# Reordering the steps of a spectral-mixing kernel: norm chains first in their steps, the real columns one step later, two half products ahead of the last second-layer unit

## The chip, the cores and the metric

The kernel is one launch on the eight cores of one Trainium2 chip. There is no traffic between the cores: each computes its own images. The metric is the device time of the slowest core, in microseconds; three runs of the kernel before are known, and one further execution was profiled.

## The reference, cut to what matters

`x` is 16 images of 32x32 pixels and 384 channels.

```python
x = x + spectral(_gn(x))        # _gn: group norm, 32 groups
x = x + experts(_gn(x))         # 4 gated "up, 3x3, down" experts, top 2 per batch
def spectral(x):
    h = relu(x @ w_pw1) ** 2 * star_scale + star_bias       # 384 -> 768
    f = rfft2(h)                                            # 32 x 17 frequencies
    o1 = relu(f (*) w1 + b1)      # complex, block diagonal, 8 blocks of 96
    o2 = softshrink(o1 (*) w2 + b2, 0.01)
    return (irfft2(o2) + h) @ w_pw2                         # 768 -> 384
```

The gates of all images need the pooled second norm of only four of them per core, and the outputs need two more, so each core runs the spectral part for six images.

## The kernel before, in words

`build` writes one instruction stream for each engine by hand, with semaphores between them. Everything is a loop `iteration(b)` over the six images, b = 0 to 5. Within an iteration TensorE (PE) goes through these stages: the inverse transform of image b-1 (`inverse_cols`, `back`, `inverse_rows`, L712 to L736), the first product `pw1` (L569 to L571), the forward transform `transform` (L580), nine steps u = 0 to 8 of the two layers, and the last product `pw2` (L667 to L669), which works in the spectral domain. An fp32 product is three matmuls: high by high, high by low, low by high parts.

**The steps.** A unit is one pair of blocks and one half of the frequencies; there are 8. Step u computes layer 1 of unit u (`layer1_x` L602, `layer1_y` L612) and layer 2 of unit u-1 (`layer2_x` L632 to L634, then `layer2_y` L645). ScalarE (ACT) applies the relu and takes the high part (L918, L920), GpSimd (POOL) takes the low part `mid_lo` (L1497). VectorE (DVE) reads the four results of a unit from PSUM in `shrunk` (L1081 and L1085, one of each for an item n = 0 to 31; items 4v to 4v+3 belong to unit v) in step v+2 and counts them in `soft_sb`. The last unit, items 28 to 31, is read after the steps. PSUM is tight: layer 2 uses banks 0 to 3 and 5 in turn, so an item's matmuls wait until an earlier item of its bank was read. In steps 1 to 4 some forward transforms are still going on; DVE combines them in `fold` (L1056, L1058) and `fold_even`.

**Pieces and real columns.** The 768 channels are eight blocks of 96 in six tiles of 128, in two sets m = 0, 1. The last block of each set is cut in pieces that SyncE (SP) moves by DMA to the other tiles (`move_last`, L516, six issues per set, three for each half of the frequencies), once the item is in `soft_sb`. When half 0 has landed, `real_columns(b, m)` (L1092 to L1098) repairs the two real columns; then ACT takes high parts (`mixed_hi`, L931) and POOL low parts (`mixed_lo`, L1504) of the tiles, counted in `mix_sb`. In the kernel before, `real_columns(b, 0)` comes in step 5 after `shrunk`, and `real_columns(b, 1)` after item 31.

**The last product.** It has eight output tiles, each of two halves: the sum over set 0 and the sum over set 1, nine matmuls each (`pw2_half`). Seven first halves are issued, then seven second halves, then the eighth tile. Tiles 4 to 7 read frequencies of half 1, the others of half 0. `OUT_ORDER` gives the order of tiles and `pw2_bank` their banks; DVE writes the results out in `pw2_out` (L1105). The third first half and later ones take banks that `shrunk` must have read first:

```python
                    if i >= 2:
                        pe.wait_ge(soft_sb, 4 * UNITS * b + 4 * (UNITS - 1) + i - 2)
```

**The norm chains.** Image b-1's second group norm is worked out in the steps of iteration b: `bn_x1` (L1122, sums over pixels, one of six in each of several steps), `aggregate` (L1136), a small averaging matmul on PE in step 4 (`group_mean`, L555), `within` on DVE (L1141 to L1147, four tiny instructions) in step 5, a second averaging matmul on PE in step 5 between `layer2_x` and `layer2_y`, `variance` (L1151) in step 6, and `rstd` on POOL in step 7. SP loads the next image (`load`, L501) when `bn_x1` is done. Iteration 4 also works out the gates (L1192 to L1236), and iteration 5 the first own image's second norm (`normed_x1`, L1174) and its `conv1` (L770) ahead of the last `layer2_y`.

Of the kernel before, what the change touches and what calls it, by code (L numbers as in the profile page):

```python
# [40 lines left out]
OUT_ORDER = tuple(range(NP2 // 2, NP2)) + tuple(range(NP2 // 2))  # L41
# [134 lines left out]
def build(nc, x, w_pw1, star, mlp1_in, mlp2_in, w_pw2, c1w, c1b, clw, clb, c2, gate_w, gate_b, tables, stencils, out, at):  # L176
    with ExitStack() as ctx:
# [9 lines left out]
        pw2_bank = bank[6:8] + bank[0:4] + bank[5:7]  # L187
# [362 lines left out]
        def _(pe):  # L550
# [108 lines left out]
            def pw2_half(b, j, m):  # L659

                i = OUT_ORDER[j]
                lower = 2 * i + 1 < SPLIT[0][1] // H
                pe.wait_ge(mix_sb, SPLITS * b + HT * (((1, 2), (4, 3))[m][not lower]))
                for k in range(HT * m, HT * (m + 1)):
                    o = pw2_bank[j][:, 0:C]
# [6 lines left out]

            def pw2(b):
                pe.wait_ge(mid_sb, 3 * UNITS * (b + 1))
                if b == 0:
                    pe.wait_ge(w_pw2_sb, 2 * HT)
                    pe.wait_ge(bias2_step, 4)
                if 0 < b < NI - 1:
                    pe.wait_ge(var2, b)
                ahead = 7  # L680
                for i in range(ahead):
                    if b == NI - 1 and i == 2:
                        pe.wait_ge(taps_sb, TAPS)
                    if i >= 2:
                        pe.wait_ge(soft_sb, 4 * UNITS * b + 4 * (UNITS - 1) + i - 2)
                    pw2_half(b, i, 0)
# [3 lines left out]
                for i in range(ahead):  # L690
                    pw2_half(b, i, 1)
                    if b < NI - 1 and i == 0:
                        group_mean(b + 1, mv[:, :, 0], mv1, gm1_ps, small_bank)
                    if b < NI - 1 and i == 2:
                        group_mean(b + 1, around, chain1, gv1_ps, small_bank)
                for i in range(ahead, NP2):
                    pe.wait_ge(pw2_sb, NP2 * b + i - ahead + 1)
                    pw2_half(b, i, 0)
                    pw2_half(b, i, 1)

            def inverse_cols(b, n):

                k, half = cols_at(n)
                if n in (0, 2):
                    pe.wait_ge(pw2_sb, NP2 * b + (NP2 - 2, NP2)[n // 2])
# [93 lines left out]
            def iteration(b):  # L799
# [26 lines left out]
                for u in range(UNITS + 1):  # L826
# [7 lines left out]
                    for group in group_of(u, 1):  # L834
                        transform(b, *group)
                    for i in range(4) if u > 0 else ():
# [49 lines left out]
        def _(act):  # L886
# [87 lines left out]
            def iteration(b):  # L974
# [16 lines left out]
                for u in range(UNITS + 1):  # L991
# [8 lines left out]
                    if u in (6, 7):  # L1000
                        mixed_hi(b, u - 4)
# [7 lines left out]
                act.wait_ge(l2_ps, 4 * UNITS * (b + 1))  # L1009
                mixed_hi(b, UNITS - 1)  # L1010
                mixed_hi(b, UNITS - 2)
# [25 lines left out]
        def _(dve):  # L1037
# [49 lines left out]
            def real_columns(b, m):  # L1087

                dve.wait_ge(pieces_moved[0], MOVED * (2 * b + m + 1))
# [10 lines left out]
            def pw2_out(b, j):  # L1100
# [4 lines left out]
                v.tensor_tensor(spectrum_out[i], pw2_bank[j][:, 0:C], twice_bias[:, i == 0], ALU.add).then_inc(pw2_sb, 1)  # L1105
# [209 lines left out]
            def iteration(b):  # L1315
# [21 lines left out]
                for u in range(UNITS + 1):  # L1337
                    if u >= 2:
# [7 lines left out]
                    if u == 5:  # L1346
# [15 lines left out]
                    if tail:  # L1362
                        if 1 <= u <= 3:
                            bn_x1(b - 1, 2 + u)
                        if u == 3:
                            aggregate(b - 1, bn2, mv2)
                        if u == 5:
                            within(b - 1, gm2_ps, small_bank, step2, chain2)
                        if u == 6:
                            variance(b - 1, gv2_ps, small_bank, var2)  # L1370
                        if u == 7:
# [3 lines left out]
                            else:  # L1375
                                pool_means(b - 1)
                shrunk(b, 4 * (UNITS - 1))
# [8 lines left out]
                real_columns(b, 1)  # L1386
# [87 lines left out]
        def _(pool):  # L1474
# [24 lines left out]
            def mixed_lo(b, v):  # L1499

                before = HT * {2: 0, 3: 1, UNITS - 1: 2, UNITS - 2: 3}[v]
# [13 lines left out]
            def iteration(b):  # L1515
# [14 lines left out]
                for u in range(1, UNITS):  # L1530
# [8 lines left out]
                    if u in (2 + 4, 3 + 4) and u < UNITS:  # L1539
                        mixed_lo(b, u - 4)  # L1540
# [65 lines left out]
```

## Time and profile before

| quantity | value |
|---|---|
| median of three runs | 882.28 us (882.0 to 882.72) |
| the profiled execution, its own time | 878.82 us |
| span of its slowest core (core 2) | 876.6 us; the eight cores 865.1 to 876.6 us |
| granted TensorE clock, mean by core | 0.951 to 0.968 |
| busy share on core 2 | PE 92%, DVE 65%, POOL 43%, ACT 36% |

All rows are of core 2. A granted clock of 1.00 is 2.4 GHz and 0.50 is 1.2 GHz. A PE busy share is taken from modelled ends of pipelined matmuls, so two starts tell more than one duration. In brackets behind an instruction stands how long its engine was idle before it and what released it.

### The profile page before, as it was taken

The page shows a single profiled execution, that of the slowest core. Times are in us where ns is not written, and L with a number is a line of the kernel's source. Part 1 is how long each engine was busy: PE and PEld are TensorE (multiplying, and loading weights), DVE is VectorE, ACT ScalarE, POOL GpSimd, SP SyncE. Part 2 cuts the span into 40 slices and gives each one's busy share as a digit, 9 for nine tenths or more (in the row PEclk, how much of TensorE's full clock was granted, in tenths as well). Part 3 has the DMA queues.
Part 4 walks back from the last instruction along what each step waited for, and adds up shares of the span by engine and source line. Part 5 has one row for each costly group of instructions (what it writes and reads, how often), then busy time and mean ns, then how long its engine had stood idle before and what let it go on. Part 6 is the DMA issues. An engine that isn't in the chain of part 4 may idle for free.

```text
span 876.6 us, 13763 instructions; the slowest of 8 cores (865.1 to 876.6 us)
## 1 busy us (share of the span) xinstructions
PE 807.9 (92%) x5114; PEld 693.1 (79%) x5114; DVE 566.0 (65%) x1442; ACT 316.4 (36%) x639; POOL 374.9 (43%) x551
## 2 busy tenths in 40 slices
PE   0969999999999999989999899999899999788986
PEld 0966769998769998769997669997679997566953
DVE  5474856477857477876377857377877377664364
ACT  2235541434441335432334432334442425332112
POOL 0354665246554246553345453345453346452200
PEclk9996999999979999999999979999999999969978
DMA  9510100200300100300200300200301100300003
GB/s 235 100 63 11 33 7 20 73 7 14 102 10 21 73 7 14 105 18 10 73 10 17 105 7 13 73 14 14 105 14 30 50 14 14 104 1 19 8 1 144
DMA packets 20006, 38.46 MB, mean 44 GB/s; under 512 B 8516, under 2 KB 9604, under 8 KB 19812
## 3 DMA queue, kind: packets, MB, share of 16 engines
q1 hardware_dynamic: 19940, 37.58, 15.4%
q8 instruction: 42, 0.69, 0.3%
q14 instruction: 24, 0.20, 0.1%
HBM read 24.39 MB, written 3.15 MB: 31 GB/s over the span
## 4 chain that ended last, share of the span: by engine, by line
PE 74%; DVE 16%; DMA 4%; issue 1%; ACT 1%; POOL 1%; SPq 1%; DVEq 0%; ACTq 0%
PE bank L602 8%; PE bank L580 6%; PE bank L667 6%; PE bank L569 6%; PE bank L570 6%; PE bank L571 6%; PE bank L668 6%; PE bank L669 6%; PE bank L612 4%; PE bank L712 4%; PE bank L645 3%; PE bank L736 3%; DMA mix_soft<-spec 3%; DVE mix_soft L1085 2%; DVE mix_soft L1081 2%; PE bank L723 2%
## 5 line engine op out<-in xcount | busy, mean ns | idle before, releaser
L1482 POOL TENSOR_TENSOR hid<-hid 128x384 f32<-128x384 f32 x96 | 85.5, 891 | 202.2 <-ACT hid L892 202.2
L1497 POOL TENSOR_TENSOR mid_lo<-mid,mid_hi 128x288 fp32r<-128x288 f32 (+1 forms) x144 | 109.3, 776 | 76.9 <-ACT mid_hi L920 75.4
L1504 POOL TENSOR_TENSOR mix_lo<-mix_soft,mix_hi 128x512 fp32r<-128x512 f32 x72 | 91.1, 1299 | 55.7 <-ACT mix_hi L931 55.7
L602 PE MATMUL bank<-spec,w 96*128 96x288 f32 (+1 forms) x384 | 108.3, 429 | 2.7 <-ACT spec L969 2.7
L569 PE MATMUL bank<-w_pw_hi,xn_hi 128*128 128x384 f32 x288 | 102.2, 355 | 8.2 <-DVE xn_lo L1169 8.2
L667 PE MATMUL bank<-w_pw_hi,mix_hi 128*128 128x384 f32 x288 | 99.7, 346 | 1.6 <-ACT xn_place L952 0.8
L570 PE MATMUL bank<-w_pw_lo,xn_hi 128*128 128x384 f32 x288 | 98.1, 341 | 0.0
L571 PE MATMUL bank<-w_pw_hi,xn_lo 128*128 128x384 f32 x288 | 98.0, 340 | 0.0
L668 PE MATMUL bank<-w_pw_lo,mix_hi 128*128 128x384 f32 x288 | 97.7, 339 | 0.0
L669 PE MATMUL bank<-w_pw_hi,mix_lo 128*128 128x384 f32 x288 | 97.6, 339 | 0.0
L892 ACT ACTIVATE hid<-bank 128x384 f32<-128x384 f32 x96 | 47.1, 491 | 134.5 <-PE bank L571 134.5
L1081 DVE SCALAR_TENSOR_TENSOR mix_soft<-bank,bias,spec 96x288 f32<-96x288 f32 (+1 forms) x144 | 70.2, 488 | 35.8 <-PE bank L645 35.7
L602 PEld LDWEIGHTS bank<-spec,w 96*128 96x128 f32 x384 | 75.0, 205 | 23.2 <-issue 9.3
L580 PE MATMUL bank<-tab,hid 128*128 128x136 f32 x576 | 83.6, 289 | 4.2 <-DVE mix L1058 4.2
L580 PEld LDWEIGHTS bank<-tab,hid 128*128 128x128 f32 x576 | 73.9, 192 | 16.3 <-issue 13.7
L1046 DVE TENSOR_TENSOR hid<-hid 128x384 f32<-128x384 f32 x48 | 27.8, 580 | 89.2 <-POOL hid L1482 89.2
L918 ACT ACTIVATE mid<-bank,bias1x 128x288 f32<-128x288 f32 (+1 forms) x96 | 46.7, 487 | 97.2 <-PE bank L602 96.7
L632 PE MATMUL bank<-mid_hi,w2x_hi 128*96 128x288 f32 (+1 forms) x192 | 63.3, 330 | 13.3 <-DVE spec L1085 8.5
L1085 DVE SCALAR_TENSOR_TENSOR mix_soft<-bank,below_at,mix_soft 96x288 f32<-96x288 f32 (+1 forms) x144 | 71.6, 497 | 5.1
L459 POOL TENSOR_TENSOR spec<-mix 128x136 f32<-128x136 f32 x72 | 34.2, 496 | 77.6 <-DVE mix L1058 77.6
L1056 DVE TENSOR_TENSOR mix<-bank,mix 128x272 f32<-128x272 f32 x72 | 31.4, 437 | 53.9 <-ACT mix L905 53.4
L920 ACT ACTIVATE mid_hi<-mid 128x288 fp32r<-128x288 f32 (+1 forms) x144 | 62.0, 430 | 4.6
(182 smaller groups left out, 1668.1 us busy)
## 6 DMA issues: line engine op xcount, KB each, us to landing
xin<-in_x SPq DMA_DIRECT2D x33, 512.0 KB, 5.5
spec<-spec SPq DMA_DIRECT2D x36, 136.0 KB, 2.3
mix_soft<-spec SPq DMA_DIRECT2D x36, 72.0 KB, 2.2
mix_soft<-spec SPq DMA_DIRECT2D x36, 64.0 KB, 2.0
x_last<-in_x SPq DMA_DIRECT2D x3, 512.0 KB, 5.5
out<-xin SPq DMA_DIRECT2D x6, 256.0 KB, 2.4
out<-x_last SPq DMA_DIRECT2D x6, 256.0 KB, 2.4
hid<-in_w_pw SPq DMA_DIRECT2D x3, 384.0 KB, 12.4
```

What stands on the lines that cost most here:

```text
L569: mm(o, hi, w_pw1_hi[:, k, cols], start=(k == 0), stop=False)
L570: mm(o, hi, w_pw1_lo[:, k, cols], start=False, stop=False)
L571: i = mm(o, xn_lo[:, k, t], w_pw1_hi[:, k, cols], start=False, stop=(k == KC - 1))
L580: i = mm(fold_banks(b, tile, parity)[t // 2][:, t % 2 * 2 * NFOLD:(t % 2 + 1) * 2 * NFOLD], hid_m[m][:, 2 * t + 1 - parity, j * P:(j + 1) ...
L602: t = mm(o, w1_of[r][:, kb, 0:P], spec[:, slot(kb), r, lo:hi], start=(r == 0), stop=(r == 1))
L667: mm(o, hi, w_pw2_hi[:, k, :], start=(k == 0), stop=False)
L668: mm(o, hi, w_pw2_lo[:, k, :], start=False, stop=False)
L669: t = mm(o, lo, w_pw2_hi[:, k, :], start=False, stop=(k == 2 * HT - 1))
L1081: v.scalar_tensor_tensor(into, z, above_at[:, kb, part:part + 1], spec[:, slot(kb), part, lo:hi].rearrange("p (f n) -> p f n", n=H), ALU.m ...
L1085: v.scalar_tensor_tensor(into, z, below_at[:, kb, part:part + 1], into, ALU.min, ALU.add).then_inc(soft_sb, 1)
L1497: g.tensor_tensor(mid_lo[at_], mid[at_], mid_hi[u // 4][at_], ALU.subtract).then_inc(mid_lo_sb, 1)
L1504: g.tensor_tensor(kept_of(mix_lo[tile], half), kept_of(mix_soft[tile], half), kept_of(mix_hi[:, tile], half), ALU.subtract).then_inc(mix_s ...
```

## The change

- In the steps of iterations 1 to 5 on DVE, `within` becomes the first instruction group of step 5 and `variance` that of step 6; both stood behind the step's `shrunk` (and, in step 5, behind `real_columns(b, 0)`). The last three `bn_x1` and `aggregate` all go to step 1.
- `real_columns(b, 0)` goes from step 5 to step 6, and `real_columns(b, 1)` from behind item 31 to ahead of item 28.
- The first two first halves of the last product are issued by PE in step 8 ahead of `layer2_x` of the last unit.
- The order of tiles, their banks, and the order in which `mixed_hi` and `mixed_lo` take the units, are new; the eighth tile is now tile 3.

```diff
-OUT_ORDER = tuple(range(NP2 // 2, NP2)) + tuple(range(NP2 // 2))
+FIRST_ORDER = 4, 5, 6, 7, 0, 1, 2
+OUT_ORDER = 0, 1, 2, 4, 5, 6, 7, 3
-        pw2_bank = bank[6:8] + bank[0:4] + bank[5:7]
+        pw2_bank = {4: bank[6], 5: bank[7], 6: bank[0], 7: bank[1], 0: bank[2], 1: bank[3], 2: bank[5], 3: bank[5]}
-                pe.wait_ge(mix_sb, SPLITS * b + HT * (((1, 2), (4, 3))[m][not lower]))
+                upper = 2 * i + 1 >= SPLIT[0][1] // H
+                pe.wait_ge(mix_sb, SPLITS * b + HT * (((2, 1), (3, 4))[m][upper]))
+            def pw2_first(b, j):
+                if j == 0:
+                    pe.wait_ge(mid_sb, 3 * UNITS * (b + 1))
+                    if b == 0:
+                        pe.wait_ge(w_pw2_sb, 2 * HT)
+                if j == 2 and b == NI - 1:
+                    pe.wait_ge(taps_sb, TAPS)
+                if j >= 2:
+                    pe.wait_ge(soft_sb, 4 * UNITS * b + 4 * (UNITS - 1) + j - 2)
+                pw2_half(b, FIRST_ORDER[j], 0)
             def pw2(b):
...
+                for j in range(2, len(FIRST_ORDER)):
+                    pw2_first(b, j)
...
+                for j, i in enumerate(OUT_ORDER[:-1]):
                     pw2_half(b, i, 1)
...
+                pe.wait_ge(pw2_sb, NP2 * b + OUT_ORDER.index(2) + 1)
+                pw2_half(b, 3, 0)
+                pw2_half(b, 3, 1)
             def inverse_cols(b, n):
-                if n in (0, 2):
-                    pe.wait_ge(pw2_sb, NP2 * b + (NP2 - 2, NP2)[n // 2])
+                if n in (0, KC):
+                    pe.wait_ge(pw2_sb, NP2 * b + (NP2 - 1, NP2)[n // KC])
@@ TensorE, step u
                     for group in group_of(u, 1):
                         transform(b, *group)
+                    for j in range(2) if last else ():
+                        pw2_first(b, j)
                     for i in range(4) if u > 0 else ():
                         layer2_x(b, u - 1, i)
@@ ScalarE
                     if u in (6, 7):
-                        mixed_hi(b, u - 4)
+                        mixed_hi(b, 9 - u)
...
+                mixed_hi(b, UNITS - 2)
                 mixed_hi(b, UNITS - 1)
-                mixed_hi(b, UNITS - 2)
@@ VectorE, real_columns
+                dve.wait_ge(soft_sb, 4 * UNITS * b + soft_done(4 * m + 2))
                 dve.wait_ge(pieces_moved[0], MOVED * (2 * b + m + 1))
@@ VectorE, step u
+                    if tail and u == 5:
+                        within(b - 1, gm2_ps, small_bank, step2, chain2)
+                    if tail and u == 6:
+                        variance(b - 1, gv2_ps, small_bank, var2)
                     if u >= 2:
                         shrunk(b, 4 * (u - 2))
...
-                    if u == 5:
+                    if u == 6:
                         real_columns(b, 0)
...
                     if tail:
-                        if 1 <= u <= 3:
-                            bn_x1(b - 1, 2 + u)
-                        if u == 3:
+                        if u == 1:
+                            for n in range(3, 2 * KC):
+                                bn_x1(b - 1, n)
                             aggregate(b - 1, bn2, mv2)
-                        if u == 5:
-                            within(b - 1, gm2_ps, small_bank, step2, chain2)
-                        if u == 6:
-                            variance(b - 1, gv2_ps, small_bank, var2)
...
+                real_columns(b, 1)
                 shrunk(b, 4 * (UNITS - 1))
...
                 for n in range(4 * (UNITS - 1) + 1, 4 * UNITS):
                     shrunk(b, n)
-                real_columns(b, 1)
@@ GpSimd
-                    if u in (2 + 4, 3 + 4) and u < UNITS:
-                        mixed_lo(b, u - 4)
+                    if u in (6, 7):
+                        mixed_lo(b, 9 - u)
+                mixed_lo(b, UNITS - 2)
                 mixed_lo(b, UNITS - 1)
-                mixed_lo(b, UNITS - 2)
```

## Rows read from the trace of the kernel before

**Rows 1.** PE's waits over the whole span: us in total, times, longest

```profile
PE bank L555 <- DVE gst L1147: 17.5, 7, 7.2
```

**Rows 2.** Timeline of PE, iterations 0, 1, 2, 4 and 5: start us, us, what

```profile
130.14 0.36 PE L632 MATMUL bank<-mid_hi,w2x_hi 128*96 128x256 f32 x1
...
135.05 0.41 PE L667 MATMUL bank<-w_pw_hi,mix_hi 128*128 128x384 f32 x1 [0.53 <-POOL mix_lo L1504]
...
244.10 0.38 PE L555 MATMUL bank<-gst,tab 128*128 128x3 f32 x2 [1.77 <-DVE gst L1147]
...
261.47 0.36 PE L632 MATMUL bank<-mid_hi,w2x_hi 128*96 128x256 f32 x1
...
265.77 0.45 PE L667 MATMUL bank<-w_pw_hi,mix_hi 128*128 128x384 f32 x1
...
375.42 0.38 PE L555 MATMUL bank<-gst,tab 128*128 128x3 f32 x2 [2.31 <-DVE gst L1147]
...
388.07 0.36 PE L632 MATMUL bank<-mid_hi,w2x_hi 128*96 128x256 f32 x1
...
634.58 0.38 PE L555 MATMUL bank<-gst,tab 128*128 128x3 f32 x2 [2.18 <-DVE gst L1147]
...
647.47 0.36 PE L632 MATMUL bank<-mid_hi,w2x_hi 128*96 128x256 f32 x1
...
655.25 0.34 PE L667 MATMUL bank<-w_pw_hi,mix_hi 128*128 128x384 f32 x1
...
664.09 0.34 PE L667 MATMUL bank<-w_pw_hi,mix_hi 128*128 128x384 f32 x1
...
665.29 0.45 PE L667 MATMUL bank<-w_pw_hi,mix_hi 128*128 128x384 f32 x1 [0.26 <-DVE gate_sb L1233]
...
768.88 0.59 PE L555 MATMUL bank<-gst,tab 128*128 128x3 f32 x2 [7.21 <-DVE gst L1147]
...
792.33 6.47 PE L770 MATMUL bank<-xn_place,c1w_sb 128*96 128x512 f32 x12
798.73 0.36 PE L645 MATMUL bank<-mid_hi,w2y_hi 64*96 64x256 f32 x2
...
803.77 0.44 PE L667 MATMUL bank<-w_pw_hi,mix_hi 128*128 128x384 f32 x1 [0.77 <-ACT xn_place L952]
```

**Rows 3.** Stretches: length, busy us of PE, PEld, DVE, ACT, POOL, granted clock, DMA, GB/s

```profile
248.00:252.00 4.00, 4.00 (x13) 1.62 (x12) 1.11 (x4) 1.84 (x5) 1.58 (x2) 0.50 0.00 0
...
376.00:380.00 4.00, 4.00 (x29) 2.48 (x25) 3.45 (x8) 1.89 (x4) 0.80 (x2) 1.00 0.02 4
...
392.00:396.00 4.00, 4.00 (x20) 3.72 (x19) 3.58 (x9) 0.00 (x0) 0.00 (x0) 0.59 0.27 61
```

**Rows 4.** Timeline of DVE, iterations 2, 4 and 5

```profile
373.12 0.23 DVE L1092 TENSOR_TENSOR spec<-mix_soft 128x64 f32<-128x64 f32 x1 [1.31 <-DMA mix_soft<-spec]
...
387.85 0.51 DVE L1081 SCALAR_TENSOR_TENSOR spec<-bank,bias,spec 96x288 f32<-96x288 f32 x1 [0.98 <-PE bank L645]
...
395.92 0.21 DVE L1092 TENSOR_TENSOR spec<-mix_soft 128x64 f32<-128x64 f32 x1
...
397.34 3.65 DVE L1122 BATCH_NORM_STATS2 stat<-xin 128x6 f32<-128x512 f32 x6
...
658.06 0.15 DVE L1209 TENSOR_TENSOR gate_tmp<-gate_tmp,tab 4x16 f32<-4x16 f32 x1
...
660.09 3.64 DVE L1122 BATCH_NORM_STATS2 stat<-xin 128x6 f32<-128x512 f32 x6
...
766.58 0.23 DVE L1092 TENSOR_TENSOR spec<-mix_soft 128x64 f32<-128x64 f32 x1 [6.20 <-DMA mix_soft<-spec]
...
784.77 3.77 DVE L1174 TENSOR_SCALAR xn_place<-xin,gst 128x1024 f32<-128x1024 f32 x3
```

**Rows 5.** Timeline of SP's queue and of ACT at the end of iteration 2

```profile
390.89 6.00 SPq L516 DMA_DIRECT2D mix_soft<-spec  x6
...
398.41 3.24 ACT L931 ACTIVATE mix_hi<-mix_soft 128x512 fp32r<-128x512 f32 x6 [10.44 <-DMA mix_soft<-spec]
```

More of the change, by code:

```diff
@@ L657, in bias_through, with pw2_half @@
                 t.then_inc(twice_ps, 1)
-            def pw2_half(b, j, m):
-                i = OUT_ORDER[j]
-                lower = 2 * i + 1 < SPLIT[0][1] // H
-                pe.wait_ge(mix_sb, SPLITS * b + HT * (((1, 2), (4, 3))[m][not lower]))
+            def pw2_half(b, i, m):
+                upper = 2 * i + 1 >= SPLIT[0][1] // H
+                pe.wait_ge(mix_sb, SPLITS * b + HT * (((2, 1), (3, 4))[m][upper]))
                 for k in range(HT * m, HT * (m + 1)):
-                    o = pw2_bank[j][:, 0:C]
+                    o = pw2_bank[i][:, 0:C]
                     hi, lo = (a[:, 2 * i + 1:2 * i + 3].rearrange("p f r n -> p (f r n)") for a in (mix_hi[:, k], mix_lo[k]))
@@ L671, in pw2_half @@
                     t.then_inc(pw2_ps, 1)
+            def pw2_first(b, j):
[8 more added lines that the diff above has]
+                pw2_half(b, FIRST_ORDER[j], 0)
             def pw2(b):
-                pe.wait_ge(mid_sb, 3 * UNITS * (b + 1))
+                for j in range(2, len(FIRST_ORDER)):
+                    pw2_first(b, j)
                 if b == 0:
-                    pe.wait_ge(w_pw2_sb, 2 * HT)
                     pe.wait_ge(bias2_step, 4)
-                if 0 < b < NI - 1:
+                elif b < NI - 1:
                     pe.wait_ge(var2, b)
[L680 to L686, printed above, removed]
                 if b == NGATE:
@@ L689, in pw2 @@
                     pe.wait_ge(gates_read, 1)
-                for i in range(ahead):
+                for j, i in enumerate(OUT_ORDER[:-1]):
                     pw2_half(b, i, 1)
-                    if b < NI - 1 and i == 0:
+                    if b < NI - 1 and j == 0:
                         group_mean(b + 1, mv[:, :, 0], mv1, gm1_ps, small_bank)
-                    if b < NI - 1 and i == 2:
+                    if b < NI - 1 and j == 2:
                         group_mean(b + 1, around, chain1, gv1_ps, small_bank)
[L696 to L699, printed above, removed]
+                pe.wait_ge(pw2_sb, NP2 * b + OUT_ORDER.index(2) + 1)
+                pw2_half(b, 3, 0)
+                pw2_half(b, 3, 1)
             def inverse_cols(b, n):
                 k, half = cols_at(n)
-                if n in (0, 2):
-                    pe.wait_ge(pw2_sb, NP2 * b + (NP2 - 2, NP2)[n // 2])
+                if n in (0, KC):
+                    pe.wait_ge(pw2_sb, NP2 * b + (NP2 - 1, NP2)[n // KC])
                 if n >= 4:
@@ L1104, in pw2_out @@
                 i = OUT_ORDER[j]
-                v.tensor_tensor(spectrum_out[i], pw2_bank[j][:, 0:C], twice_bias[:, i == 0], ALU.add).then_inc(pw2_sb, 1)
+                v.tensor_tensor(spectrum_out[i], pw2_bank[i][:, 0:C], twice_bias[:, i == 0], ALU.add).then_inc(pw2_sb, 1)
             def back(b, t):
@@ L1499, in mixed_lo @@
             def mixed_lo(b, v):
-                before = HT * {2: 0, 3: 1, UNITS - 1: 2, UNITS - 2: 3}[v]
+                before = HT * {3: 0, 2: 1, UNITS - 2: 2, UNITS - 1: 3}[v]
                 for n, (tile, half) in enumerate(splits_of(v)):
```

## The prediction, made before the changed kernel was run

> **What bounds the kernel now.** I read the spans of the cores first, then PE's waits, then the timeline around each long wait, and the granted clock by stretches last. PE is busy for 92% of the span, so only its waits and its slow clock can be won. The longest wait is L555, the second averaging matmul in step 5: 17.5 us in 7 times [rows 1]. Iterations 1 to 4 have one such wait each, of 1.8 to 2.3 us, iteration 5 one of 7.2 us [rows 2]; the rest lies outside the steps.
>
> The cause stands in DVE's timeline of iteration 2. DVE finishes item 15 and then waits 1.31 us for the pieces of set 0 to land, repairs the real columns, and only then runs `within`, for which PE waits [rows 4]. In iteration 5 the pieces queue behind the load of `x_last` and DVE sits for 6.20 us [rows 4].
>
> The second loss is the clock. In iteration 1 the wait of 1.77 us is followed by a stretch at 0.50, which is 1.2 GHz [rows 2, 3]. From L555 to item 28 iteration 1 takes 261.47 - 244.10 = 17.4 us, iteration 2, which waited longer and kept 1.00, 388.07 - 375.42 = 12.65 us [rows 2, 3]: 4.7 us lost. Iteration 3 repeats iteration 1, iteration 4 repeats 2. In iteration 2 the granted clock is 0.59 at the start of the last product, 4 x 0.41 = 1.6 us lost [rows 3].
>
> **Norm chains first (steps 5 and 6).** What `within` needs comes from PE at the end of step 4, ahead of `layer2_y`, so in its new place DVE does it in the time in which it waits for that `layer2_y` anyway; four tiny instructions, 0.8 us, beside idle time of about 1 us (0.98 us ahead of item 24 [rows 4], step 5 is alike), at worst 0.3 us late for item 12. PE then finds `chain2` done at L555. Gain: 1.8, 2.3, 2.2, 2.2 us in iterations 1 to 4. The 4.7 us of slow clock go with the wait in iterations 1 and 3. `variance` is the same case at a cost of nothing.
>
> **Statistics in step 1.** Two more `bn_x1` (six take 3.65 us [rows 4]) and `aggregate` make 1.55 us more on DVE ahead of item 0, and as much less in steps 2 and 3. DVE is full in steps 2 to 4 either way, so PE waits up to 0.8 us in step 2 and gets it back in step 4, where it goes by DVE's pace. Bounds: nothing, and 0.8 us in each of five iterations where step 4 does not return it; I take nothing. The load of the next image follows `bn_x1` on SP, ahead of the moves of tiles 4 and 5, so it is earlier too and no longer beside the pieces of set 0.
>
> **Real columns of set 0 in step 6.** 1.42 us (395.92 to 397.34 [rows 4]) behind item 19. Items 20 on come some 2 us later, so it is covered. In iteration 5 the pieces still land at 766.6 [rows 4]; items 16 to 19 now end at about 766.2, so hardly any wait is left.
>
> **Step 8 and the first half products, iterations 0 to 3.** Let E be the start of item 28 in the kernel before, which is where PE is free after step 7. A half product is 1.56 us (17 triples of matmuls from 655.25 to 664.09, 0.52 each, three per half [rows 2]). Before, seven first halves start at E + 4.3 (261.47 to 265.77 [rows 2]) and end at E + 15.2. After, two go first, to E + 3.1; the last unit's layer 2, about 2.5 us without its waits, follows, and the third half, to about E + 7.1. The fourth needs item 28 read, and here the change adds a wait: `real_columns(b, 1)` stands ahead of item 28 and waits for a DMA. Item 26 is read at E + 2.8, when SP starts six issues in 6.00 us [rows 5]; the third begins at about E + 4.0 and lands 2.2 us later (ACT starts 398.41, 2.1 us after the sixth began at about 396.3 [rows 5]), at E + 6.3. DVE has the columns done at E + 7.7 and item 28 at E + 8.7. PE waits 1.6 us, and four halves later it is at E + 15.0. So the move buys only 0.2 us; it replaces three short waits by one. In iteration 0 first halves started at 135.05, E + 4.9 [rows 2], so there it buys 0.8. The second halves then need `mix_sb` for set 1: ACT and POOL deliver half 0 at about E + 12.3 and half 1 at E + 18.3, against E + 15 and E + 20; no wait.
>
> **Iteration 4** has the gates. Behind item 31 stand 2.0 us of gate instructions (658.06 to 660.09), 4.0 us of statistics and the copy of the gates (665.07, L1233), for which PE waits before the second halves [rows 2, 4]. Item 31 ends later now: E + 7.7 + 0.95 + 0.8 (first gate part) + 2.75 = E + 12.2, the copy E + 18.5. PE starts second halves at E + 18.6 and not at 665.29 - 647.47 = E + 17.8 [rows 2]: a loss of 0.8 us, with a wait of 3 us.
>
> **Iteration 5.** PE was free for L555 at 768.88 - 7.21 = 761.67 [rows 2]; with the undisturbed 12.65 us, E = 774.3, against 787.1. Two halves, to 777.4. Item 31 needs item 26 read; DVE has read item 23 at 772, then does three `normed_x1` (3.77 us [rows 4]) behind POOL's `rstd`, so item 26 is read at 779.1 and PE is through at 779.6. `conv1` took 6.4 us partly at the slow clock [rows 2]; between 3.2 and 6.4 I take 5.2, to 784.8. From `layer2_y` to the third half is 803.77 - 798.73 = 5.0 us [rows 2], a chain on DVE and ACT that the two halves used to cover and no longer do. The third half starts at 789.8 instead of 803.8: gain 14.0 us. If its new waits grow, half of that.
>
> **The order of tiles** puts tile 7's output seventh; `inverse_cols` waits for it up to 0.15 us more per iteration, 0.7 us in all.
>
> **Clock after the new waits.** Three new gaps on PE are as long as the old: 1.6 us in iterations 0 to 3, 3 us in iteration 4, 4 us in iteration 5. Of the four waits at L555 two were followed by a slow clock. In the product such a loss is 1.6 us [rows 3]. Taken: half of four and both of the long, (2 + 2) x 1.6 = 6.4 us; bounds 0 and 9.6. The Trainium skill, page "TensorE: Matmul & The Clock Gate", section "HAM oscillation — how this bites in real kernels", ties the loss to long idle gaps; by that rule only the last two gaps would cost, 3.2 us, and the sum below would be 30.2 us. The trace speaks against it with a gap of 1.77 us before a stretch at 0.50 [rows 2, 3], so the sum goes by the row.
>
> **Sum.** 0.8 + (1.8 + 4.7 + 0.2) + (2.3 + 1.6 + 0.2) + (2.2 + 4.7 + 0.2) + (2.2 - 0.8) + 14.0 = 34.1 us; less 6.4 and 0.7, 27.0 us. The profiled execution took 878.8 us, so 851.8; the median of the runs stands 3.5 us higher, at 882.3, and 27.0 less is 855.
>
> **Rivals.**
> - *The clock holds after the new gaps.* As in iterations 2 and 4 at L555. Gain 33.4 us, 849 us. The same page says in "Part 1: The HAM clock gate" that the monitor runs free of the kernel, so this can differ from run to run. Chance 0.15.
> - *The clock falls at each gap, and step 4 does not return step 2's wait.* Gain 34.1 - 9.6 - 0.7 - 4 = 20 us, 862 us. For it: DVE is full there. Chance 0.15.
> - *Iteration 5 gives half.* The taps chain, `normed_x1` and the late pieces hold PE in its place. Gain 20 us, 862 us. Chance 0.12.
> - *Slower: the wait for the pieces ahead of item 28.* It is passed on to the fourth half product one for one, six times. It decides from a landing 27 / 6 = 4.5 us later than mine; the one that met a load, in iteration 5, kept DVE idle for 6.20 us [rows 4], and six of those cost 37 us against a gain of 27: 892 us. Against: SP has no load queued there. Chance 0.04.
> - *The gaps only move and nothing is won.* Chance 0.01.
>
> The forecast itself has 0.53, with its own range of 850 to 860. To hold 8 in 10 the range takes in the first three rivals: 846 to 865. A measurement of this kernel tells about 0.2% from no change. Faster by more than that 0.95, within it 0.01, slower 0.04.
>
> **What would show it.** The waits of PE at L555 in steps 5 gone (under 6 us in total, none of 7); DVE idle for 2 to 3 us before L1092 at the end of each iteration, ended by the DMA; a new wait of PE of 1 to 2 us at the product's first line, ended by item 28, one of 3 us by the gates' copy and one of 4 us by the taps; a mean granted clock of 0.96 to 0.98. I am wrong if DVE waits first in step 5 for L555's first matmul long enough to hold back item 12, if the waits at layer 2 in steps 2 and 4 grow, or if iteration 5 is not some 12 us shorter.

## The result, and the profile after

The changed kernel takes 878.7 us in the median, the kernel before 882.3 us in the same set of runs: a ratio of 0.9953, interval 0.9934 to 0.9972, so 0.5% or 3.6 us faster, where 27 us were forecast. Run again on another chip it took 879.0 us against 880.0 us (ratio 0.9991, 0.9951 to 1.0031), which can't be told from no change. All medians and ratios here leave out the runs in which one die showed a lower clock than the other and took longer; the ratios compare mean times.

The profiled execution's slowest core is core 1, with a span of 876.4 us. In the code of the changed kernel L555 is L556, L632 is L633, L1081 and L1085 (`shrunk`) are L1087 and L1091, the real columns' L1092, L1093, L1097 and L1098 are L1099, L1100, L1104 and L1105, and `mid_lo` and `mix_lo` on POOL are L1504 and L1511; a run whose edit adds lines has them two to five lines off. The busy time of each engine, from the page:

```profile
PE 800.8 (91%) x5114; PEld 690.1 (79%) x5114; DVE 592.9 (68%) x1442; ACT 317.3 (36%) x639; POOL 378.1 (43%) x551
```

DVE runs as many instructions as before, 1442, and is busy for 592.9 us instead of 566.0. Nothing was added to it, so instructions have become longer. Those of PE's waits over the span (us in total, times, longest) that bear on the argument, which answer to [rows 1]:

```profile
PE bank L667 <- DVE spec L1091: 7.7, 4, 2.9
PE bank L633 <- DVE mix_soft L1091: 6.3, 21, 0.4
PE bank L633 <- POOL mid_lo L1504: 5.9, 5, 1.2
PE bank L656 <- DVE twice_bias L1305: 5.5, 1, 5.5
PE bank L667 <- ACT xn_place L958: 4.1, 1, 4.1
PE bank L667 <- DVE gate_sb L1240: 3.4, 1, 3.4
PE bank L556 <- DVE gst L1154: 1.8, 2, 0.9
```

The wait for the second averaging matmul, 17.5 us in seven times, is down to 1.8 us, which lie at the start and the end of the program: that part did what it was to do. The three waits at L667 that were forecast are there: 0.6 to 2.9 us for item 28 in iterations 0 to 3 (forecast 1.6), 3.4 us for the gates (3), 4.1 us for the taps (4). But two stand in the list that the prediction does not have: five of 1.2 us in step 7 (L633) and one of 5.5 us in iteration 0 (L656).

Both lead to DVE's groups of instructions (busy us, mean ns of one | idle before). The kernel after:

```profile
L1105 DVE TENSOR_TENSOR mix_soft<-spec 128x62 f32<-128x62 f32 x36 | 21.3, 598 | 0.0
L1100 DVE TENSOR_TENSOR spec<-mix_soft 128x64 f32<-128x64 f32 x36 | 14.0, 390 | 0.0
L1099 DVE TENSOR_TENSOR spec<-mix_soft 128x64 f32<-128x64 f32 x36 | 13.9, 386 | 16.5 <-DMA mix_soft<-spec 16.5
```

and the same three in the kernel before:

```profile
L1092 DVE TENSOR_TENSOR spec<-mix_soft 128x64 f32<-128x64 f32 x36 | 9.9, 275 | 9.1 <-DMA mix_soft<-spec 9.1
L1093 DVE TENSOR_TENSOR spec<-mix_soft 128x64 f32<-128x64 f32 x36 | 9.6, 268 | 0.0
L1098 DVE TENSOR_TENSOR mix_soft<-spec 128x62 f32<-128x62 f32 x36 | 7.4, 211 | 0.0
```

The mean of the 128x62 form goes from 211 to 598 ns. The timeline of DVE in step 6 of iteration 2 (start us, us), which answers to the row of 395.92 in [rows 4], shows where:

```profile
384.73 0.62 DVE L1099 TENSOR_TENSOR spec<-mix_soft 128x64 f32<-128x64 f32 x1
...
385.68 0.82 DVE L1099 TENSOR_TENSOR spec<-mix_soft 128x64 f32<-128x64 f32 x1
386.43 1.31 DVE L1100 TENSOR_TENSOR spec<-mix_soft 128x64 f32<-128x64 f32 x1
387.66 0.15 DVE L1104 TENSOR_TENSOR mix_soft<-spec 128x2 f32<-128x2 f32 x1
387.73 1.29 DVE L1105 TENSOR_TENSOR mix_soft<-spec 128x62 f32<-128x62 f32 x1
...
389.02 1.30 DVE L1105 TENSOR_TENSOR mix_soft<-spec 128x62 f32<-128x62 f32 x1
...
390.32 0.21 DVE L1105 TENSOR_TENSOR mix_soft<-spec 128x62 f32<-128x62 f32 x1
390.45 0.47 DVE L1087 SCALAR_TENSOR_TENSOR mix_soft<-bank,bias,spec 96x256 f32<-96x256 f32 x1
```

and POOL's in the same time:

```profile
384.41 0.86 POOL L1504 TENSOR_TENSOR mid_lo<-mid,mid_hi 128x288 fp32r<-128x288 f32 x1 [0.17 <-ACT mid_hi L926]
385.54 0.88 POOL L1504 TENSOR_TENSOR mid_lo<-mid,mid_hi 128x288 fp32r<-128x288 f32 x1 [0.28 <-ACT mid_hi L926]
386.38 3.86 POOL L1511 TENSOR_TENSOR mix_lo<-mix_soft,mix_hi 128x512 fp32r<-128x512 f32 x3
```

The columns take 390.45 - 384.73 = 5.72 us. The forecast had 1.42. Each long instruction of DVE ends within 0.1 us of the end of one of POOL's: three `mix_lo` of 3.86 / 3 = 1.29 us, three of DVE of 1.29 to 1.31 us. The L1105 at 390.32, behind the last of them, is back at 0.21. Items 20 to 23 are read 4.3 us later than with 1.42 us, and TensorE waits at L633 in step 7. The list of waits names POOL's `mid_lo` for the first of them, but the `mid_lo` that this matmul reads were done at 386.4; item 20's read ends at 391.44, and the matmul starts at 391.58.

### The profile page after: what moved, and what is told of

Same layout as the page of the kernel before. It is cut to its first block, busy times and chain, and to the rows that moved or that the text cites. A ratio compares the mean times of both kernels' runs of the same rounds, so it can differ in the third digit from the quotient of the medians.

```text
span 876.4 us, 13785 instructions; the slowest of 8 cores (870.5 to 876.4 us)
## 1 busy us (share of the span) xinstructions
PE 800.8 (91%) x5114; PEld 690.1 (79%) x5114; DVE 592.9 (68%) x1442; ACT 317.3 (36%) x639; POOL 378.1 (43%) x551
## 4 chain that ended last, share of the span: by engine, by line
PE 58%; DVE 33%; issue 3%; DMA 3%; ACT 1%; SPq 1%; POOL 0%; DVEq 0%; ACTq 0%
PE bank L570 6%; PE bank L571 6%; PE bank L572 6%; PE bank L603 5%; DVE mix_soft L1087 5%; PE bank L581 5%; DVE mix_soft L1091 5%; PE bank L716 4%; PE bank L667 4%; PE bank L740 3%; PE bank L668 3%; PE bank L669 3%; PE bank L613 3%; DVE xn_lo L1176 2%; DVE mix_soft L1105 2%
## 5 line engine op out<-in xcount | busy, mean ns | idle before, releaser
L1504 POOL TENSOR_TENSOR mid_lo<-mid,mid_hi 128x288 fp32r<-128x288 f32 (+1 forms) x144 | 109.6, 781 | 55.5 <-ACT mid_hi L926 54.5
L1511 POOL TENSOR_TENSOR mix_lo<-mix_soft,mix_hi 128x512 fp32r<-128x512 f32 x72 | 93.2, 1321 | 62.2 <-ACT mix_hi L937 62.2
L667 PE MATMUL bank<-w_pw_hi,mix_hi 128*128 128x384 f32 x288 | 104.0, 361 | 16.3 <-DVE spec L1091 7.7
L603 PE MATMUL bank<-spec,w 96*128 96x288 f32 (+1 forms) x384 | 102.2, 410 | 2.7 <-ACT spec L975 2.7
L668 PE MATMUL bank<-w_pw_lo,mix_hi 128*128 128x384 f32 x288 | 100.9, 350 | 0.0
L669 PE MATMUL bank<-w_pw_hi,mix_lo 128*128 128x384 f32 x288 | 100.7, 350 | 0.0
L603 PEld LDWEIGHTS bank<-spec,w 96*128 96x128 f32 x384 | 71.6, 195 | 21.3 <-issue 9.0
L1087 DVE SCALAR_TENSOR_TENSOR mix_soft<-bank,bias,spec 96x288 f32<-96x288 f32 (+1 forms) x144 | 70.0, 486 | 14.4 <-PE bank L646 14.4
L1091 DVE SCALAR_TENSOR_TENSOR mix_soft<-bank,below_at,mix_soft 96x288 f32<-96x288 f32 (+1 forms) x144 | 71.5, 497 | 5.1
L667 PEld LDWEIGHTS bank<-w_pw_hi,mix_hi 128*128 128x128 f32 x288 | 57.5, 200 | 20.0 <-DVE spec L1091 9.0
L633 PE MATMUL bank<-mid_hi,w2x_hi 128*96 128x288 f32 (+1 forms) x192 | 60.7, 316 | 12.6 <-DVE mix_soft L1091 6.3
```

What stands on the lines that cost most here:

```text
L603: t = mm(o, w1_of[r][:, kb, 0:P], spec[:, slot(kb), r, lo:hi], start=(r == 0), stop=(r == 1))
L667: mm(o, hi, w_pw2_hi[:, k, :], start=(k == 0), stop=False)
L668: mm(o, hi, w_pw2_lo[:, k, :], start=False, stop=False)
L669: t = mm(o, lo, w_pw2_hi[:, k, :], start=False, stop=(k == 2 * HT - 1))
L1087: v.scalar_tensor_tensor(into, z, above_at[:, kb, part:part + 1], spec[:, slot(kb), part, lo:hi].rearrange("p (f n) -> p f n", n=H), ALU.m ...
L1091: v.scalar_tensor_tensor(into, z, below_at[:, kb, part:part + 1], into, ALU.min, ALU.add).then_inc(soft_sb, 1)
```

## The experiments

Medians in us; in brackets the ratio to the kernel before on the same chip, with its interval. The kernel before ran at 879.5 to 881.3 us on these chips. To compare traces I use the starts of the averaging matmuls on PE (L555, L556 in the changed kernel). Each iteration has one beside its last product, one in step 4 and one in step 5 that reads `gst` (below: "`gst`"). The distances are those from the product to step 4, from step 4 to `gst`, and from `gst` to the next product.

**The real columns of set 0 at the start of step 6.**

```
                     if tail and u == 6:
                         variance(...)
+                    if u == 6 and more:
+                        real_columns(b, 0)
...
-                    if u == 6:
+                    if u == 6 and not more:
                         real_columns(b, 0)
```

> The changed kernel with the real columns of set 0 taken from behind item 19 to the start of step 6, ahead of item 16, in iterations 0 to 4 (iteration 5 as in the change). GpSimd has no instruction there (in iteration 2 of the changed kernel it is idle from 380.1 to 383.4 us). Theory (the columns are long because VectorE's instructions with two inputs in SBUF wait while GpSimd works): the twelve instructions take 1.4 to 2.0 us instead of 5.7 us, items 20 to 23 are read 3 to 4 us earlier, TensorE's waits in step 7 (1.18 + 0.30 + 0.30 us in iteration 2) go, its wait of 5.5 us in iteration 0 shrinks to under 1.5 us; 5 + 4 x 2.3 = 14 us less, about 865 us. Rival (they are long for the operation itself, or because of ScalarE or the DMAs): still 5 us or more, now ahead of items 16 to 19, and the time is 878 us or more.

Measured: 855.5 (0.9715, 0.967 to 0.976). All twelve instructions, in iteration 2, from 367.35 to 368.79, 1.44 us:

```profile
367.35 0.23 DVE L1099 TENSOR_TENSOR spec<-mix_soft 128x64 f32<-128x64 f32 x1
...
368.65 0.22 DVE L1105 TENSOR_TENSOR mix_soft<-spec 128x62 f32<-128x62 f32 x1
368.79 0.50 DVE L1087 SCALAR_TENSOR_TENSOR mix_soft<-bank,bias,spec 96x288 f32<-96x288 f32 x1
```

So 23.2 us of the change's shortfall hang on where these twelve instructions stand. That was more than the 14 us I expected. Iteration 0 gives 7.3 us (the product's averaging matmul at 147.77 instead of 155.06) where I had 5, and the next four give 15.7 us where I had 9: the distance from `gst` to the product is 29.07, 31.88, 29.05 and 35.46 us in iterations 1 to 4, where the changed kernel has 34.75, 34.32, 32.09 and 40.01. A part of that is clock: behind iteration 1's wait for item 28 it is 1.00, where the changed kernel has 0.57 in 276 to 280 us.

**Only POOL's work moved.**

```
-                    if u in (6, 7):
-                        mixed_lo(b, 9 - u)
+                    if u == 7:
+                        mixed_lo(b, 3)
+                        mixed_lo(b, 2)
```

> The changed kernel with VectorE's order untouched; only GpSimd's three 128x512 subtractions of mixed_lo(3) are taken from step 6 to step 7, behind hidden_lo(7). Theory (the port): the columns of set 0 meet only the three mid_lo of hidden_lo(6), 0.8 to 0.9 us each, and take 3.5 us or less instead of 5.7 us; the L1105 of 1.29 us are back at 0.21 us. The time falls by less than the 2 us in each iteration, since the first halves of the product then wait for mix_lo: 872 to 879 us. Rival (length from the place in VectorE's order, whatever GpSimd does): 5.5 us or more, time 879 us or more.

Measured: 880.7 (1.0003, 0.9956 to 1.0049). For the lengths the theory held, for the time it did not. DVE's program is the changed kernel's, and its columns fall from 5.8 to 2.53 us, first start to last end. In iteration 2:

```profile
384.15 0.62 DVE L1099 TENSOR_TENSOR spec<-mix_soft 128x64 f32<-128x64 f32 x1
...
385.10 0.82 DVE L1099 TENSOR_TENSOR spec<-mix_soft 128x64 f32<-128x64 f32 x1
385.85 0.21 DVE L1100 TENSOR_TENSOR spec<-mix_soft 128x64 f32<-128x64 f32 x1
...
386.06 0.21 DVE L1105 TENSOR_TENSOR mix_soft<-spec 128x62 f32<-128x62 f32 x1
```

The two that are still long meet POOL's two `mid_lo`; the rest are at 0.21. The rival, that the place in DVE's order makes them long, is out. The time did not fall, where I expected 872 to 879 us, as the product now waits for `mix_lo` six times, 21.3 us:

```profile
394.94 0.66 PE L667 MATMUL bank<-w_pw_hi,mix_hi 128*128 128x384 f32 x1 [2.96 <-POOL mix_lo L1511]
```

**POOL's instruction halved.** Each `mix_lo` of `mixed_lo(3)` as two of 128x256; DVE and PE untouched.

```
+                    to, a, c = (kept_of(t, half) for t in (mix_lo[tile], mix_soft[tile], mix_hi[:, tile]))
+                    if v == 3:
+                        g.tensor_tensor(to[:, 0:4], a[:, 0:4], c[:, 0:4], ALU.subtract)
+                        g.tensor_tensor(to[:, 4:8], a[:, 4:8], c[:, 4:8], ALU.subtract).then_inc(mix_sb, 1)
...
```

> The changed kernel with each 128x512 subtraction of mixed_lo(3) on GpSimd split into two of 128x256 (half the elements each); VectorE's and TensorE's programs untouched. Theory (a VectorE instruction with two inputs in SBUF waits for the whole GpSimd instruction that it meets, and slips in between two): the longest L1105 falls from 1.30 us to about 0.7 us, the length of one half; the twelve columns' instructions, with twice as many gaps to slip into, take 3.5 to 4.5 us instead of 5.8 us; the time falls by 3 to 8 us. Rival (the two engines share the memory's bandwidth in proportion, whatever the length of an instruction): L1105 stays at 1.2 to 1.3 us and the columns at 5.8 us.

Measured: 868.8 (0.9867, 0.9792 to 0.9943), 10 us less than the changed kernel on the same chip, more than the 3 to 8 I expected. DVE and then POOL in iteration 2:

```profile
384.25 0.74 DVE L1105 TENSOR_TENSOR mix_soft<-spec 128x62 f32<-128x62 f32 x1
384.92 0.15 DVE L1104 TENSOR_TENSOR mix_soft<-spec 128x2 f32<-128x2 f32 x1
384.99 0.75 DVE L1105 TENSOR_TENSOR mix_soft<-spec 128x62 f32<-128x62 f32 x1
```

```profile
384.13 0.78 POOL L1514 TENSOR_TENSOR mix_lo<-mix_soft,mix_hi 128x256 fp32r<-128x256 f32 x1
384.88 0.78 POOL L1513 TENSOR_TENSOR mix_lo<-mix_soft,mix_hi 128x256 fp32r<-128x256 f32 x1
```

With POOL's instruction at 0.78 us, L1105 has 0.74 and 0.75 us instead of 1.30, and the columns 4.7 us, a little above the 4.5 I had as the upper bound. DVE's instruction, with 128x62 elements of its own, waits for one whole instruction of POOL and slips in between two. The rival, a shared bandwidth, had L1105 at 1.2 to 1.3 us and is out.

**The bias first in iteration 0.** `bias_carried(0)` is DVE's copy to `twice_bias` (L1305), for which TensorE waits at L656.

```
-                    if u == 6:
-                        real_columns(b, 0)
                     if not tail and u in (6, 7):
                         bias_carried(u - 6)
+                    if u == 6:
+                        real_columns(b, 0)
```

> The changed kernel with one swap in iteration 0's step 6 (and no effect elsewhere): the copy bias_carried(0) ahead of the real columns of set 0. Theory: TensorE's wait of 5.5 us for twice_bias in iteration 0 was the whole of the columns' length; it falls to under 1 us, and the wait that takes its place at item 20 is at most 2 us: 3 to 5 us less, 874 to 876 us. Rival (items 20 to 23 come as late as before and take it all back): within 1 us of the changed kernel, 879 us.

Measured: 872.3 (0.9892, 0.9829 to 0.9954), 6.4 us less for one copy of 0.54 us put ahead; I expected 3 to 5. PE's L656 no longer waits:

```profile
119.19 4.03 PE L656 MATMUL bank<-xn_place,bias_rows 128*128 128x384 f32 x12
```

where it began at 125.53, after 5.51 us of waiting, in the changed kernel. The product's first averaging matmul comes at 146.81 instead of 155.06. The columns themselves take 1.51 us there, against 6.28. This time DVE was already in the middle of the twelve when POOL's next `mid_lo` came, and this one is long, 1.82 us where the changed kernel has 0.86. It ends 0.66 us behind the last of DVE's twelve (at 120.03), so it waited for more than one of them:

```profile
118.87 1.82 POOL L1504 TENSOR_TENSOR mid_lo<-mid,mid_hi 128x288 fp32r<-128x288 f32 x1 [0.32 <-ACT mid_hi L926]
```

**Norm chains first, alone.** The kernel before with `within` and `variance` of the second norm ahead of the items, nothing else.

```
                 for u in range(UNITS + 1):
+                    if tail and u == 5:
+                        within(b - 1, gm2_ps, small_bank, step2, chain2)
+                    if tail and u == 6:
+                        variance(b - 1, gv2_ps, small_bank, var2)
                     if u >= 2:
                         shrunk(b, 4 * (u - 2))
```

> The kernel before with one part of the change alone: within and variance of the second norm ahead of the items in steps 5 and 6; real columns, statistics and the last product as before. By the prediction's terms: the waits at L555 go (1.8 + 2.3 + 2.2 + 2.2 us) with 4.7 us of slow clock in iterations 1 and 3, and in iteration 5 VectorE's wait of 6.2 us for the pieces is passed to items 16 on, of which 2 to 6 us come back: 17.9 us plus 1 to 5 us, 860 to 864 us, and the real columns stay near 1.4 us, since they stand in step 5. Rival (the gaps only move to layer 2's items in step 6): 878 to 882 us.

Measured: 851.7 (0.9675, 0.9637 to 0.9713), 8 us below the range I gave it. By the medians on this chip, 879.8 and 851.7, one of the change's parts is worth 28 us alone, and the others cost all but some 4 of them. The averaging matmuls in iteration 2:

```profile
365.48 0.28 PE L555 MATMUL bank<-gst,tab 128*128 128x3 f32 x2
...
394.92 0.28 PE L555 MATMUL bank<-mv,tab 128*128 128x3 f32 x2
```

That is 29.44 us from `gst` to the product (29.45 in iteration 3), with the old order of the last product. In iteration 1 it is 30.92 us, at a granted clock of 0.62 for 4 us (256 to 260) after three waits of 0.4 us at layer 2.

**Statistics in step 1, alone, on top of the last.**

```
-                        if 1 <= u <= 3:
-                            bn_x1(b - 1, 2 + u)
-                        if u == 3:
-                            aggregate(b - 1, bn2, mv2)
+                        if u == 1:
+                            for n in range(3, 2 * KC):
+                                bn_x1(b - 1, n)
+                            aggregate(b - 1, bn2, mv2)
```

> The kernel before with the norm chains first (e4_norm_only) and a second part alone: the six bn_x1 and the aggregate all in steps 0 and 1 instead of steps 0 to 3. The prediction put it at nothing (bound 0.8 us in each of five iterations). In the changed kernel steps 1 to 4 took 0.5 us more in each iteration (89.38 us from the product's first averaging matmul to that of step 4, against 88.88). Theory: 89.4 us here too, against 88.88 in e4_norm_only, 2.5 us in all, 854 us. Rival (the 0.5 us come from elsewhere in the change, as the order of the tiles): 88.9 us and 851.7 us.

Measured: 854.1 (0.9678, 0.9619 to 0.9737). From product to step 4 it takes 88.97 us in each of four iterations, where e4 has 88.89: 0.1 us, so the rival is near right and my theory, 0.5 us, is not. The two medians differ by 2.4 us on two chips, their ratios not at all; the trace of PE decides.

**Real columns of set 1 behind item 31, on top of the early columns.**

```
-                real_columns(b, 1)
                 shrunk(b, 4 * (UNITS - 1))
...
                 for n in range(4 * (UNITS - 1) + 1, 4 * UNITS):
                     shrunk(b, n)
+                real_columns(b, 1)
```

> e1_cols_early with the real columns of set 1 back behind item 31, so that nothing waits for the pieces ahead of item 28; the two first halves stay ahead of the last layer 2. Theory (the wait for the pieces is passed on to the fourth half product): TensorE's waits at L667 for items 28 on (1.15, 2.67, 1.14, 1.09 us in iterations 1 to 4) go, with the slow clock behind the one of 2.67 us: 3 to 7 us less than 855.8, 849 to 853 us, where set 1's mix_lo is still in time for the second halves. Rival: the real columns, 1.4 us and a DMA wait later, now hold back mixed_hi and mixed_lo of set 1 and a wait of the same size stands ahead of the second halves: 855 to 860 us.

Measured: 857.5 (0.9724, 0.9656 to 0.9792): the rival. The waits for item 28 are gone, and four others are there, all alike:

```profile
394.25 0.41 PE L667 MATMUL bank<-w_pw_hi,mix_hi 128*128 128x384 f32 x1 [1.61 <-POOL mix_lo L1513]
```

From `gst` to the product 29.48 us in iterations 1 to 3, at a granted clock of 1.00 in spite of the wait.

**The load of `x_last` behind the pieces, on top of the norm chains.**

```
-                if not more:
-                    load(b, x_last, x_again)
                 for m in range(2):
                     move_last(b, m)
+                if not more:
+                    load(b, x_last, x_again)
```

> e4_norm_only with one move on SyncE: the load of x_last behind the moves of the pieces in iteration 5. Theory (the pieces land late because they queue behind that load): VectorE's wait for the pieces in iteration 5 falls from 6 us to about 1.3 us as in the others, TensorE's wait of 3.93 us at L632 goes with the slow clock behind it: 4 to 6 us less than 851.7, 846 to 848 us. Rival (they are late for the spectrum's own moves): 851 to 852 us.

> e7_xlast_later unaltered, on another chip and in more runs, to measure the version that beats both kernels: 843 to 848 us; from step 4's averaging matmul to the product's first one 29.4 us in the iterations that keep the clock, 31 us in those that lose it.

Measured: 844.6 from two runs (0.9577, 0.9487 to 0.9667), a little below the 846 to 848 I gave it, and 844.0 from five runs on another chip (0.9599, 0.9567 to 0.963). There `gst` to the product takes 30.97, 29.44, 30.92 and 32.27 us in iterations 1 to 4. DVE waited 6.71 us for the pieces of iteration 5 in e4:

```profile
747.13 0.45 DVE L1092 TENSOR_TENSOR spec<-mix_soft 128x64 f32<-128x64 f32 x1 [6.71 <-DMA mix_soft<-spec]
```

and does not wait for them at all in e7:

```profile
740.29 0.21 DVE L1092 TENSOR_TENSOR spec<-mix_soft 128x64 f32<-128x64 f32 x1
```

SP's queue in e4 and then in e7:

```profile
734.71 1.54 SPq L501 DMA_DIRECT2D x_last<-in_x  x3
```

```profile
734.68 38.87 SPq L516 DMA_DIRECT2D mix_soft<-spec  x12
```

The pieces are issued 1.6 us earlier without the loads ahead of them (734.68 instead of 736.29) and are there at least 6.8 us earlier, so most of the delay was in the loads' transfers and not in their issue. This version is 4% faster than both kernels, with two moves of a few lines each.

**The whole change, mended.** Columns of set 0 at the start of step 6, those of set 1 behind item 31, statistics in steps 1 to 3, `x_last` later; the new order of tiles and the two early first halves stay.

> The changed kernel (its order of tiles, its two first halves ahead of the last layer 2) with the real columns of set 0 at the start of step 6 in all six iterations, those of set 1 behind item 31, statistics spread over steps 1 to 3 as before, and the load of x_last behind the moves of the pieces. Against e7_xlast_later it differs by the last product's order alone. Theory (with its waits gone the early halves buy 0.2 to 0.8 us in iterations 0 to 4 and 4 us in iteration 5, where the two first halves no longer stand behind conv1): 840 to 844 us. Rival (the early halves buy nothing and the order of tiles costs 0.7 us): 847 to 850 us.

Measured: 851.6 (0.9655, 0.960 to 0.9711), outside both ranges. It is 7 us behind e7, from which it differs by the place of set 0's columns (1.5 us long against 2.1), by the early halves and by the last product's order. Between the two traces (7.5 us) lie: 0.4 us more in each of iterations 1 to 4 from the product to step 4 (89.29 against 88.89) and 1.4 us in iteration 5; 5.2 us in iteration 4 (36.08 against 30.88 us from `gst` to the product, with waits of 2.41 us at L766 and 3.59 us for the gates' copy); 1.9 us behind the last averaging matmul (30.4 against 28.5 us), where the granted clock is 0.50 for four microseconds in e8 and 0.81 in e7. Iterations 1 to 3 give 1.4 us back and iteration 5 0.8 us. Why the clock of the closing stretch differs is open; in e12 this stretch takes 27.1 us.

**Early halves in iteration 5 alone, on top of `x_last` later.**

```
-                for i in range(ahead):
+                for i in range(0 if b < NI - 1 else 2, ahead):
...
+                    if last and not more:
+                        pe.wait_ge(mid_sb, 3 * UNITS * (b + 1))
+                        pw2_half(b, 0, 0)
+                        pw2_half(b, 1, 0)
                     for i in range(4) if u > 0 else ():
                         layer2_x(b, u - 1, i)
```

> e7_xlast_later with two first halves of the last product taken ahead of the last unit's layer 2, in iteration 5 alone; order of tiles, real columns, and iterations 0 to 4 as in the kernel before. Theory (there VectorE and ScalarE are behind at item 28 and the halves cover it; TensorE waits 2.14 us at L632 in that iteration in e7): 1 to 3 us less than e7_xlast_later (843 to 846 us): 841 to 844 us. Rival (the halves are only moved, and the chain from the last layer 2 to the taps is uncovered, 4 us as in the changed kernel): 845 to 848 us.

Measured: 860.5 (0.9754, 0.9691 to 0.9817), slower than e7 by 16 us, worse than either theory. The early halves meet a wait that neither had:

```profile
759.11 0.66 PE L667 MATMUL bank<-w_pw_hi,mix_hi 128*128 128x384 f32 x1 [5.25 <-POOL mix_lo L1508]
```

The clock is at 0.50 behind this wait, and again behind one of 4.14 us at 776.31. The upper tiles need `mixed_lo(3)`, and in the order of before POOL does that after `mixed_lo(2)`. Early halves need the change's swap of the two. In the changed kernel the swap also lets POOL meet the real columns: `mixed_lo(2)`, which the kernel before has in step 6, needs the columns' result and can't run beside them, while `mixed_lo(3)` needs only the pieces of half 1.

**The changed kernel again.**

> The changed kernel unaltered, on the same chip as the two others, as their measure: 879 us by every theory; its twelve columns' instructions in step 6 take 5.8 us and its wait for twice_bias 5.5 us.

Measured: 879.0 (0.9991, 0.9951 to 1.0031); the columns take 5.80 us, and the wait for `twice_bias` is 5.51 us, as in the first trace.

## Why the prediction was wrong, by its own steps

- **Real columns of set 0 in step 6** is the step that failed. "1.42 us ... so it is covered" took its price from the row of 395.92, where POOL has nothing to do; in step 6 POOL works, the step took 5.7 us and was not covered. It cost the 23.2 us between the changed kernel and e1. That POOL's instructions make it long is shown from DVE's side (e1) and from POOL's (e2, e10). In iteration 0 the columns met POOL already in the kernel before: the same twelve instructions took 4.0 us there and 1.5 to 2.4 us elsewhere, and two of them are as long as POOL's 1.95 / 2 beside them:

```profile
110.16 1.02 DVE L1092 TENSOR_TENSOR spec<-mix_soft 128x64 f32<-128x64 f32 x1
111.11 1.03 DVE L1093 TENSOR_TENSOR spec<-mix_soft 128x64 f32<-128x64 f32 x1
```

```profile
110.11 1.95 POOL L1509 TENSOR_TENSOR w_pw_lo<-xn_place,w_pw_hi 128x384 fp32r<-128x384 f32 x2
```

- **Norm chains first.** Right in its mechanism: from the averaging matmul of step 4 to `gst` it takes 5.70 us in every iteration, where before it took 7.63 to 8.17 and 13.05. Its size is near right too: in iterations 1 to 4 the traces of before and e4 differ by 9.1 us up to `gst` and by 9.2 us from `gst` to the product (9.8 less in iterations 1 to 3, 0.6 more in iteration 4), 18.3 us where 17.9 were forecast, or 19.5 with the 1.6 us of iteration 2's product. The slow clock did not go whole, as iteration 1 gave 3.3 us of its 4.7. Iteration 5 gives 7.35 us up to `gst` and loses 2.1 behind it, where the pieces' wait went from L555 to layer 2. That makes 23.5 of the 27.2 us of span between the traces. The other 3.7 us lie in iteration 0 and behind iteration 5, where this edit has no instruction; the product of iteration 0 comes at 145.4 to 147.6 us in kernels that are the same up to there.
- **Iteration 0.** 0.8 us of gain became 7.5 us of loss (6.2 in e11). The working did not follow DVE's queue: `bias_carried(0)` stands behind the columns and TensorE waits for it (e3).
- **Statistics in step 1.** Nothing was forecast, and 0.1 us per iteration was measured (e5).
- **Order of tiles**, 0.7 us in all: the last product's new order costs 0.4 us from product to step 4 in each of iterations 1 to 4 (e8), 1.6 us. In iteration 5 it is 1.4 us in e8, and 0.5 us in e11, statistics included. Which of its parts does so is open.
- **Step 8 and the first halves.** With the columns out of the way the balance of 0.2 us is about right: 29.07 us from `gst` to the product in e1 against 29.44 in e4. The waits for item 28 are 1.1 us and once 2.7 us, where 1.6 was forecast. Without the wait another of 1.61 us comes, for `mix_lo` (e6).
- **Iteration 4.** Forecast 0.8 us lost and a wait of 3 us for the gates' copy; in e8 the wait is 3.6 us and the loss against e7 5.2 us, with the slow clock and 2.4 us at L766 for the gates' diagonal, which the sum did not have. With the wait at L555 gone, this iteration lost 0.8 us from step 4 to the product in e1, as forecast, and 5.3 us in the changed kernel.
- **Iteration 5.** 14.0 us to the third half. L556 came at 772.64 - 766.94 = 5.70 us after step 4's; from there to the third half it takes 802.80 - 772.64 = 30.16 us, 2.0 more than the working gives, though the columns alone are 4.3 us longer than it has them. From step 4 to the third half the kernel before takes 47.9 us and the changed one 35.9, a gain of 12.1 us and not 14.0, and up to the next averaging matmul 9.8 us of it are left. The wait for the taps is 4.07 us, as forecast at 4.
- **The clock.** 6.4 us of new loss were taken, on half of the waits of 1.6 us and both of the long. Waits of 1.1 us (e1) and 1.61 us (e6) left the clock at 1.00. Around 1.8 and 2.8 us it went either way: 0.57 followed a wait of 1.76 us in e3, 1.00 the one of 1.78 us in the changed kernel, 0.57 one of 2.88 us there and 1.00 one of 2.78 us in e10. Behind those of 2.96 us and more in the changed kernel and e2 it always fell. After the changed kernel's of 2.44 us at 404.79 (length, busy us of PE, granted clock, DMA, GB/s):

```profile
400.00:404.00 4.00, 2.35 (x19) 1.00 0.17 41
404.00:408.00 4.00, 3.21 (x12) 0.72 0.07 17
408.00:412.00 4.00, 4.00 (x21) 0.86 0.14 34
```

But e4 fell to 0.62 after three waits of 0.4 us in a row, so the length of one wait alone does not tell it. The mean clock was forecast at 0.96 to 0.98 and is 0.961 to 0.969 over the cores.

The medians in a row: 879.8 before, 851.7 with the norm chains (28.1 less), 855.5 with statistics, the last product's order and the early columns too (3.8 more), 878.7 with the columns of set 0 behind item 19 (23.2 more). Two such medians of one kernel on different chips differ by up to 3 us, so a term under that rests on traces only. That e1 lies at the forecast of 855 is in part luck: iteration 5 gave 9.9 us in its trace where the sum has 14.0, iteration 2 gave 1.7 where it has 4.1, the way from product to step 4 took 3.4 us more over five iterations, and the clock kept 1.00 behind three of its four waits for item 28 in iterations 1 to 4, where half was taken as lost. Of the rivals none named the columns, and the one nearest to what was measured, that nothing is won, had a chance of 0.01.

## What to carry to other kernels

Before an instruction of VectorE with both inputs in SBUF is moved, look at what GpSimd does in the place it goes to, and price it by one GpSimd instruction for each that it meets; a row from a stretch in which GpSimd is idle gives only a lower bound. Follow what stands behind it on its own queue, iteration 0 too. And run the parts of a bundle one by one: here one part gave all the gain, and another took most of it back.

## What the runs showed of the hardware

VectorE's `tensor_tensor` with two SBUF inputs of 128x62 to 128x64 elements, 0.21 us alone, takes as long as the GpSimd `tensor_tensor` that it meets: 1.30 us beside 128x512, 1.02 us beside 128x384, 0.75 us beside 128x256. When VectorE was first, GpSimd's 128x288 took 1.82 us for 0.86. The Trainium skill, page "SBUF — State Buffer", section "Who interferes with whom", has the rule: a VectorE instruction with two inputs in SBUF contends with a GpSimd instruction that reads SBUF, the shared ports are an exclusive lock, and the order of issue decides who blocks. These traces agree, with the lengths above; in e3 GpSimd was held by a run of VectorE's instructions and not by one. VectorE's instructions that read one input from PSUM beside the same work of GpSimd keep their 0.46 to 0.52 us. One more was long beside GpSimd, a `tensor_scalar` of 128x3 with both its scalars in SBUF:

```profile
L1187 DVE TENSOR_SCALAR pool_in<-mv,gst 128x3 f32<-128x3 f32 x4 | 5.3, 1316 | 0.0
```

The kernel before has 562 ns for it in the same count; no run took this one apart. In iteration 4 TensorE waits 1.42 us for it (L754).
